# Attention with two layers per pair: the second element's weighing and both output projections moved beyond the iteration's border

**Profiler page.** How to read it: one execution, slowest core, us unless ns; L and a number is a source line. 1 busy time by engine, 2 the same in 40 slices (tenths; PEclk the granted TensorE clock), 3 DMA queues, 4 the chain that set the end, 5 groups by cost and what they waited for, 6 DMA issues and landing times.

```text
span 846.5 us, 17328 instructions
## 1 busy us (share of the span) xinstructions
PE 760.6 (90%) x5015; PEld 600.5 (71%) x5015; DVE 614.6 (73%) x1016; ACT 480.4 (57%) x1067; POOL 569.1 (67%) x770
## 2 busy tenths in 40 slices
PE   4878989999999999999999999999999999988672
PEld 3766877868686877878687786868778686867531
DVE  4665877959587795959688695859769595976633
ACT  4737475573837457484746657384655738474250
POOL 3935678594867859486775949576685948654514
PEclk9989999999999999999999999999999999999776
DMA  8224242423434242333425132342424234232410
GB/s 304 78 65 115 70 128 76 115 72 104 121 109 105 85 122 77 97 102 112 102 95 137 68 102 81 112 115 93 127 74 116 67 105 121 88 79 94 98 55 25
DMA packets 55756, 84.88 MB, mean 100 GB/s; under 512 B 9520, under 2 KB 29616, under 8 KB 55600
## 3 DMA queue, kind: packets, MB, share of 16 engines
q1 hardware_dynamic: 55008, 84.25, 34.5%
q10 hardware_dynamic: 720, 0.27, 0.2%
HBM read 24.72 MB, written 8.39 MB: 39 GB/s over the span
## 4 chain that ended last, share of the span: by engine, by line
PE 68%; SPq 12%; DMA 7%; issue 4%; DVE 3%; POOL 3%; ACT 2%; POOLq 0%; DVEq 0%; ACTq 0%
PE banks L788 13%; PE banks L879 8%; SPq L374 8%; PE banks L892 7%; DMA qstack<-mrep 5%; PE banks L826 4%; SPq L378 4%; PE banks L904 4%; PE banks L828 4%; PE banks L906 4%; PE banks L827 4%; PE banks L905 4%; PE banks L807 2%; PE banks L850 2%; PE banks L774 2%
## 5 line engine op out<-in xcount | busy, mean ns | idle before, releaser
L1526 DVE TENSOR_REDUCE maxima<-banks 128x4 f32<-128x512 f32 x256 | 161.1, 685 | 8.2 <-PE banks L850 8.2
L1187 ACT ACTIVATE prob<-banks 128x512 f32<-128x512 f32 x256 | 133.5, 633 | 4.7 <-PE banks L879 4.3
L1551 DVE RECIPROCAL dens<-dens 128x512 f32<-128x512 f32 x32 | 107.3, 3353 | 39.7 <-DMA dens<-sides 39.7
L788 PE MATMUL banks<-ta,att 128*128 128x130 f32 x1024 | 119.7, 275 | 2.9 <-POOL ta L560 2.9
L788 PEld LDWEIGHTS banks<-ta,att 128*128 128x128 f32 x1024 | 118.1, 190 | 4.9 <-POOL ta L560 3.5
L1121 ACT ACTIVATE att<-banks,negmax 128x512 f32<-128x512 f32 x128 | 87.7, 689 | 51.7 <-DVE negmax L1476 51.7
L1476 DVE TENSOR_REDUCE negmax<-banks 128x1 f32<-128x512 f32 x128 | 86.5, 687 | 28.1 <-PE banks L775 26.8
L879 PE MATMUL banks<-qstack,kstack 128*128 128x512 f32 x256 | 76.9, 418 | 21.3 <-DMA qstack<-mrep 19.6
L625 POOL TENSOR_TENSOR atl<-at,ath 128x512 fp32r<-128x512 f32 x32 | 46.6, 1455 | 66.6 <-ACT ath L1199 66.6
L553 POOL TENSOR_TENSOR ta<-ta,cb_s 128x516 f32<-128x516 f32 x64 | 76.7, 1208 | 18.9 <-ACT ta L1129 18.9
L879 PEld LDWEIGHTS banks<-qstack,kstack 128*128 128x128 f32 x256 | 47.2, 192 | 52.8 <-issue 29.6
(11 more groups left out here) (145 smaller groups left out, 2010.5 us busy)
## 6 DMA issues: line engine op xcount, KB each, us to landing
qstack<-qh SPq DMA_DIRECT2D x128, 128.0 KB, 2.3
xs<-in_x SPq DMA_DIRECT2D x16, 512.0 KB, 3.5
ys<-in_ctx SPq DMA_DIRECT2D x16, 512.0 KB, 3.4
kstack<-kph SPq DMA_DIRECT2D x128, 64.0 KB, 2.0
qstack<-ql SPq DMA_DIRECT2D x64, 128.0 KB, 2.3
dens<-sides SPq DMA_DIRECT2D x64, 128.0 KB, 2.0
out_x<-late SPq DMA_DIRECT2D x32, 256.0 KB, 2.2
kstack<-kpl SPq DMA_DIRECT2D x64, 64.0 KB, 2.0
```

The lines of the kernel that those rows point to most:

```text
L788: last = mm(o, att[:, j, n, bass.ts(m, P)], ta[:, j, n, 0:BW], start=n == 0, stop=n == KC - 1)
L1187: nc.scalar.activation(prob[:, 2 * p + odd], banks[:, slot(plan, f"st{j}{kv}")], exp_f).then_inc(sem["prob_done"], 1)
L1526: nc.vector.tensor_reduce(maxima[:, 0, :, p, :, g].rearrange("x o j -> x j o"), banks[:, slot(plan, f"mx{g}{p}")].rearrange("x (j o s) -> ...
L1551: nc.vector.reciprocal(dens[:], dens[:]).then_inc(sem["dinv_done"], 1)
```

**Old kernel.**

| | before |
|---|---|
| median of 3 runs | 848.0 us (844.47 to 851.06) |
| profiled execution, time | 848.32 us |
| profiled execution, span | 846.5 us |
| TensorE (PE) busy | 760.6 us, 90% |
| VectorE (DVE) busy | 614.6 us, 73% |
| GpSimd (POOL) busy | 569.1 us, 67% |
| ScalarE (ACT) busy | 480.4 us, 57% |
| mean granted TensorE clock | 0.973 of full speed |

**Computes.**

```python
# layer 0, per element: x, y are 128 x 512
x_q = einsum('oc,bcn->bno', w_qk, y); x_k = einsum('oc,bcn->bon', w_qk, x)
x_v = einsum('oc,bcn->bon', w_v, x) + b_v
attention = softmax(einsum('bnc,bcm->bnm', x_q, x_k), axis=-1)
attention = attention / (1e-07 + attention.sum(axis=1, keepdims=True))
x_r = relu(einsum('oc,bcn->bon', w_t, x - einsum('bcn,bnm->bcm', x_v, attention)) + b_t)
x = x + x_r
# layer 1: 32 heads in 8 groups of 4, 16 wide, 128 positions
q = x @ Wq + bq; k = y @ Wk + bk; v = y @ Wv + bv
attn = softmax(q k^T / 4 + mask)
z = (attn v) @ Wo + bo + x
out = (z - mean(z)) * rsqrt(var(z) + 1e-06) * gamma + beta
```

**Patch.** The weighing of a pair's second element (inverse_denominators and weigh_out for j = 1, with at_high and at_low behind them) and the first of its output projections are moved over the iteration's border, to the work of pair i - 2, where the second projection lay already. Residual additions, row statistics and the output's bank follow them. All orders of all engines, and the ring of banks with them, are laid out anew. No operation is added or left out.

Of the new orders the diff below shows TensorE's and VectorE's of the iteration, the start of TensorE's last part, and the moved lines of GpSimd and ScalarE; the lines of the old orders of `iteration` on TensorE and VectorE stand in the kernel above and are left out, as are the orders of the first iterations and of the DMA queue.

```diff
             RELEASE[f"r{j}"] = ("xr_done", j, 2)
-            RELEASE[f"wo{j}"] = ("res_done", j, 2 + j)
+            RELEASE[f"wo{j}"] = ("res_done", j, 3)
             for k in range(4):
...
 
             def out_project(q, plan, i, j):
                 name = f"wo{j}"
-                if isinstance(i, int) and i == 1:
+                if isinstance(q, int) and q == 0:
                     pe.wait_ge(wo_ready, 1)
                 wait(pe, "atl_done", q, j)
-                wait_slot(pe, plan, name, i, have=("atl_done", -1 - j, j))
+                wait_slot(pe, plan, name, i, have=("atl_done", -2, j))
                 o = banks[:, slot(plan, name)]
                 for g in range(G):
                     mm(o, ath[:, g], wo_h[:, g], start=g == 0, stop=False)
...
             def iteration(i, plan, s0, s1, s2, s3, masked):
                 q = i - 1
                 if s1:
+                    tva_project(i, plan, 0, 0)
                     energy(i, plan, 0, 0)
                     energy(i, plan, 0, 1)
                     energy(i, plan, 0, 2)
+                    energy(i, plan, 0, 3)
+                    energy(i, plan, 1, 0)
+                if s3:
+                    out_project(i - 2, plan, i, 0)
+                if s1:
+                    tva_project(i, plan, 0, 1)
+                    tva_project(i, plan, 0, 2)
                 if s2:
                     q_project(q, plan, i, 0)
+                    q_project(q, plan, i, 1)
                     max_scores(q, plan, i, 0, masked)
+                if s1:
+                    tva_project(i, plan, 0, 3)
+                if s2:
                     q_project(q, plan, i, 2)
+                if s1:
+                    tva_project(i, plan, 1, 0)
+                    tva_project(i, plan, 1, 1)
+                if s2:
                     max_scores(q, plan, i, 1, masked)
                     q_project(q, plan, i, 3)
                 if s1:
+                    tva_project(i, plan, 1, 2)
+                    tva_project(i, plan, 1, 3)
+                if s2:
+                    max_scores(q, plan, i, 2, masked)
+                    max_scores(q, plan, i, 3, masked)
+                if s3:
+                    out_project(i - 2, plan, i, 1)
+                if s1:
+                    ctx_transpose(i, plan, 0)
+                    ctx_transpose(i, plan, 1)
+                    energy(i, plan, 1, 1)
+                    energy(i, plan, 1, 2)
+                if s0:
+                    z_project(i, plan, 0)
+                if s1:
+                    energy(i, plan, 1, 3)
+                if s2:
+                    max_spread(q, plan, i)
+                if s1:
+                    attend(i, plan, 0, 0)
+                    attend(i, plan, 0, 1)
+                if s2:
+                    scores(q, plan, i, 0, 0, masked)
+                    scores(q, plan, i, 0, 1, masked)
+                    scores(q, plan, i, 0, 2, masked)
+                    scores(q, plan, i, 0, 3, masked)
+                    scores(q, plan, i, 0, 4, masked)
+                if s1:
+                    kv_project(i, plan, "k", 0, "k_ps")
+                if s2:
+                    scores(q, plan, i, 0, 5, masked)
+                    scores(q, plan, i, 0, 6, masked)
+                    scores(q, plan, i, 0, 7, masked)
+                if s0:
+                    z_project(i, plan, 1)
+                if s2:
+                    residual_transpose(q, plan, i, 0)
+                    values(q, plan, i, 0, 0)
+                    values(q, plan, i, 0, 1)
+                    scores(q, plan, i, 1, 0, masked)
+                    scores(q, plan, i, 1, 1, masked)
+                    scores(q, plan, i, 1, 2, masked)
+                    scores(q, plan, i, 1, 3, masked)
+                if s1:
+                    kv_project(i, plan, "v", 1, "v_ps")
+                if s2:
+                    scores(q, plan, i, 1, 4, masked)
+                    scores(q, plan, i, 1, 5, masked)
+                if s1:
+                    attend(i, plan, 1, 0)
+                    attend(i, plan, 1, 1)
+                if s2:
+                    scores(q, plan, i, 1, 6, masked)
+                    residual_transpose(q, plan, i, 1)
+                    scores(q, plan, i, 1, 7, masked)
+                    values(q, plan, i, 1, 0)
+                    values(q, plan, i, 1, 1)
+                if s1:
+                    v_transpose(i, plan)
...
+            def last_iteration(i, plan, s0, s1, s2, s3, masked):
+                q = i - 1
+                if s3:
+                    out_project(i - 2, plan, i, 0)
+                if s2:
+                    q_project(q, plan, i, 0)
+                    q_project(q, plan, i, 1)
+                    max_scores(q, plan, i, 0, masked)
+                    q_project(q, plan, i, 2)
+                    q_project(q, plan, i, 3)
+                    max_scores(q, plan, i, 1, masked)
+                    max_scores(q, plan, i, 2, masked)
+                    max_scores(q, plan, i, 3, masked)
+                if s3:
+                    out_project(i - 2, plan, i, 1)
+                if s2:
+                    max_spread(q, plan, i)
...
+                if s1:
+                    add_bias(i, 0, 0)
+                    add_bias(i, 0, 1)
+                if s3:
+                    at_low(i - 2, 1)
+                if s1:
+                    scale_values(i, 0)
+                    add_bias(i, 1, 0)
+                    add_bias(i, 1, 1)
...
+                if s3 and (s1 or s2):
+                    scale_shift(i - 2, 1)
+                if s2:
+                    at_low(q, 0)
+                if s1:
+                    x2_low(i, 0)
+                if s2:
+                    residual_bias(q, 1)
...
+                    tva_raw(i, plan, 0, 2)
                 if s2:
                     q_high(q, plan, 1)
+                if s3:
+                    at_high(i - 2, 1)
+                if s1:
...
                     exp_scores(q, plan, 1, 7)
                     keep_sums(q, plan, 1, 0)
+                    at_high(q, 0)
                     keep_sums(q, plan, 1, 1)
-                    at_high(q, 0)
-                if s1:
...
                 if s1:
                     energy_max(i, plan, 0, 0)
                     energy_max(i, plan, 0, 1)
                     energy_max(i, plan, 0, 2)
+                    energy_max(i, plan, 0, 3)
+                if s3:
+                    inverse_denominators(i - 2, 1)
+                    residual_add(i - 2, plan, 0)
+                if s1:
+                    energy_max(i, plan, 1, 0)
+                if s3:
+                    weigh_out(i - 2, 1)
                 if s2:
                     q_low(q, plan, 0)
                 if s1:
+                    row_inverse(i, 0)
+                if s3:
+                    row_statistics(i - 2, 0)
                 if s2:
                     score_max(q, plan, 0, 0)
                     score_max(q, plan, 0, 1)
+                    q_low(q, plan, 1)
                     score_max(q, plan, 0, 2)
                     score_max(q, plan, 0, 3)
+                    q_low(q, plan, 2)
                     score_max(q, plan, 1, 0)
                     score_max(q, plan, 1, 1)
                     score_max(q, plan, 1, 2)
+                    score_max(q, plan, 1, 3)
                     q_low(q, plan, 3)
                     score_max(q, plan, 2, 0)
                     score_max(q, plan, 2, 1)
                     score_max(q, plan, 2, 2)
                     score_max(q, plan, 3, 0)
                     score_max(q, plan, 3, 1)
                     score_max(q, plan, 3, 2)
+                if s3:
+                    residual_add(i - 2, plan, 1)
+                if s2:
                     score_max(q, plan, 3, 3)
+                if s3:
+                    row_statistics(i - 2, 1)
+                if s2:
                     max_split(q)
                 if s1:
                     ctx_low(i, plan, 0)
                 if s2:
                     max_rows(q, plan)
                 if s1:
+                    energy_max(i, plan, 1, 1)
+                if s3:
+                    root_guess(i - 2)
+                if s1:
+                    energy_max(i, plan, 1, 2)
+                    energy_max(i, plan, 1, 3)
+                    ctx_low(i, plan, 1)
+                if s0:
+                    z_low(i, plan, 0)
+                if s1:
+                    row_inverse(i, 1)
+                    layer0_out(i, plan, 0)
+                    k_low(i, plan)
+                if s0:
+                    z_low(i, plan, 1)
+                if s2:
+                    inverse_denominators(q, 0)
+                    weigh_out(q, 0)
+                if s1:
+                    layer0_out(i, plan, 1)
...
```

More of the change, by code:

```diff
@@ L440, in iteration @@
                     stack_q(q)
-                    stack_maxima(q)
                 if load_next:
@@ L444, in iteration @@
                 if s2:
```

(166 more changed lines are left out.)

165 lines of the change are left out of this document (17 added, 148 removed), and 36 rows, old and new, of tables (FIRST_WIDE_USES, LAST_WIDE_USES, WIDE_USES).

**Forecast.** TensorE was taken to bound the kernel, busy 49.97 of 52 us. Terms of -17 us (maxima's transfer), -3 us (last pair) and +3 us (stretch of the maxima) summed to -17 us: 831 us, range 812 to 853 us.

**After the run.** New time over old: 0.942, so faster.

The changed kernel takes 799.7 us against 849.5 us (medians of four runs each); the ratio is 0.942, with a 95% interval of 0.938 to 0.947. The profiled execution's span goes from 846.5 to 795.0 us.

What follows compares the result with a forecast made beforehand.

Steps and rivals of the forecast that it cites:

- Only its waits, about 2 us in 52, can move: TensorE mid-run, busy 49.97 of 52 us with unchanged work per pair: only its waits and the two ends can move.
- The transfer of the maxima, -17 us: First scores' wait on the row maxima's transfer, 19.6 us in all: 1.4 us more cover removes nearly all, -17 us.
- VectorE's longer list in the stretch of the maxima, +3 us: Maxima stretch: VectorE gets 5.8 us more, TensorE some 4 us; late banks cost TensorE 0.2 us a pair, +3 us.
- VectorE as the limit of that stretch: Maxima stretch: TensorE waits 2 us a pair for VectorE, +13 us net, 861 us; slower by over 1% got 0.16.
- The last pair, -3 us: Wait of 4.8 us on the maxima's split, taken for the last pair's: an output projection now comes ahead, -3 us.

Runs made afterwards that it cites:

- the first try with less cover: Changed kernel with the first attention block ahead of the maxima's spread, two energies and a z projection behind it, VectorE's context split earlier: 854.6 us, 1.007 of before.

**Why the prediction was wrong.**

The direction was right; the size was not. 831 us was forecast, with 812 us as the lower bound, and 799.7 us was measured: 50 us less than before, not 17.

**The main cause of the outcome.** TensorE does the same work, but loses less time between its calls: 2.84 us a pair instead of 6.13, out of 48.68 us before and 45.39 us after. The largest part, 2.0 of the 3.3 us, lies between the last scores for the row maxima and the end of the first scores proper. While TensorE needs the maxima there, it now has 9.80 us of other work in place of 4.93, and the loss falls from 2.99 to 0.96 us. With 2.8 us of that work taken out again, the second projection, the loss there goes back to 2.6 us, and that is the whole of the 1.6 us that a pair then takes more (826.1 us in all). The other moves are needed in this layout: with VectorE's reciprocal and weighing put back over the border a pair takes 2.4 us more (835.7 us in all), with the first projection put back 5.8 us more (880.7 us, of which 1.6 us a pair are a lower clock), and in both the added loss lies outside that stretch. These losses add up to far more than the gain of 3.3 us, so they can't be read as shares of it.

**"Only its waits, about 2 us in 52, can move": the step that failed.** The shown idle time was taken for all that could be won. By the starts of the matmuls 6.1 us of a pair's 48.7 were lost before. The larger part of it was shown as busy, because a matmul of 512 columns is shown 0.39 us long and the next could start 0.23 us after it: a wait is hidden until it is longer than the difference. The shown idle time fell from 2.0 to 0.3 us a pair, which is half of the gain; in the same 52 us the number of matmuls rose by 5.8%, from 345 to 365. The Trainium skill, Perfetto Trace Analysis, "Identifying the Most-Contended Engine", says that the busy share of matmuls isn't a good measure of how near TensorE is to its limit, and names the busy time of the weight loads as one of two better ones. This trace agrees: in these 52 us the weight loads go from 39.96 to 42.05 us, by 5.2%, matmul busy time only by 3.5%.

**The transfer of the maxima, -17 us: the mechanism of this term was wrong too.** The wait of 19.6 us of the first scores on that transfer was read as time that comes back once it is covered. With the transfer and its wait taken out of the kernel before, whole, a pair takes 48.69 us, as with it, and 7 us come back at the ends alone. A wait for a bank that VectorE frees takes its place at once (1.33 us); with that bank freed early as well only 0.43 us a pair is gained, and ScalarE's exponentials of the scores start as late after the spread as before, 4.28 against 4.22 us. In the changed kernel, cover shortened by 1.05 us costs 0.25 us a pair; the transfer itself was 0.8 us quicker there, so this run doesn't price cover alone. SyncE's queue is a further chain that ends at this place in the kernel before:

```profile
410.38 2.49 SPq L378 DMA_DIRECT2D qstack<-ql  x4
...
412.48 0.28 DVE L1547 CAST mrep<-banks 128x128 fp32r<-128x128 f32 x1
...
412.92 0.64 SPq L384 DMA_DIRECT2D qstack<-mrep  x1
```

SyncE issues the queries' rows in twelve calls back to back, the last four of them here, and the transfer right behind them, 0.16 us after VectorE has its data ready. By these rows an earlier spread alone could have brought the transfer forward by some 0.2 us at most. The new order moves all of these: energies and their maxima come ahead of the spread, a projection lies in front of them, and behind the spread lies attention, whose inputs are long ready and whose banks the first five scores don't take.

**VectorE's longer list in the stretch of the maxima, +3 us.** The forecast had TensorE lose 0.2 us a pair more there, since VectorE gets a reciprocal and four operations in addition. The list grew as said, but the loss in that stretch fell, from 1.97 to 1.15 us a pair. TensorE's shown waits there, for VectorE's maxima and for the low parts of the queries, go from 8.3 to 1.9 us in all. The reciprocal now starts right behind the first four maxima of energies, without a wait, and the second projection gives VectorE time to finish the last maxima: with that projection taken out of the gap, TensorE waits 0.9 us a pair for them. VectorE as the limit of that stretch, which the prediction named as the strongest way to the other side, did not come.

**The last pair, -3 us.** The wait of 4.8 us on the split of the maxima was rightly put there, and it is gone; the pair's interval fell by 7.0 us, 3.7 more than that of a pair in the middle. This term came out near its size.

**What stays open.** Of the 3.3 us, 1.3 lie outside the stretch around the spread, most of it in steps of 0.1 to 0.4 us at many calls; no run takes them apart, and their cause stays open. Not all of it need be waits: the projections of k and of v took 1.54 us each in every pair before and take 1.43 us after, with no wait shown at either. A part of the new order that would gain by itself in the kernel before was not found: the runs on that kernel take waits away, they don't move work in.

**What to carry to other kernels.**

When an engine looks almost fully busy, measure the distance from start to start of its instructions against the same instruction at full pace: what is lost between them is about the most that a new order can win, and the shown idle time may be a third of it, as here. Before putting a price on a wait, look for what would hold the same instruction if the wait were gone: the bank it writes, that bank's reader, and the next engine in the chain. In a tight pipeline of several engines, moves that look like separate gains are one layout; undoing one of them can cost more than all of them brought, as here 5.8 us against 3.3.

**What the runs showed of the hardware.**

TensorE's clock can fall in the middle of a loop, at waits of one to two microseconds. In the first try with less cover TensorE stands 0.96 and then 1.69 us, with two scores between. Waits of that run in TensorE's timeline:

```profile
372.49 0.71 PE L875 MATMUL banks<-qstack,kstack 128*128 128x512 f32 x2 [0.96 <-DMA qstack<-mrep]
...
374.89 1.71 PE L875 MATMUL banks<-qstack,kstack 128*128 128x512 f32 x3 [1.69 <-DVE ta L1496]
```

And its windows (PE busy first, the granted clock behind POOL's):

```profile
373.00:374.00 1.00, 0.20 (x1) 0.00 (x0) 0.36 (x3) 1.00 (x4) 0.77 (x5) 1.00 0.00 0
374.00:375.00 1.00, 0.11 (x1) 0.14 (x1) 0.96 (x5) 0.46 (x1) 0.94 (x1) 0.63 0.00 0
...
380.00:381.00 1.00, 1.00 (x4) 0.80 (x3) 0.00 (x0) 1.00 (x3) 0.00 (x0) 0.50 0.00 0
381.00:382.00 1.00, 1.00 (x10) 0.65 (x12) 0.00 (x0) 1.00 (x3) 0.00 (x0) 0.96 0.00 0
```

The clock falls during the second wait and is at the lower of its two levels, 1.2 instead of 2.4 GHz, for 6.8 us here, and for about half as long in most other pairs, though TensorE is busy again from 375 us on. The k projection behind it takes 2.28 us there on the average of the pairs, instead of 1.43 us. So such a pair pays twice for its waits. The Trainium skill, TensorE: Matmul & The Clock Gate, Part 1, says that the low clock is the resting state and that activity releases it; these rows agree. Neither the kernel before nor the one after shows it in the middle of the run. Nor does every wait of this length bring it: with VectorE's weighing put back TensorE stood some 2.05 us in one piece in each pair, and the granted clock was 1.00 from 205 to 781 us.

A transfer of 64 KB that is needed soon took longer close behind a large load: 3.51 us from issue to use 0.96 us after a load of 512 KB was issued, 2.74 us at 2.01 us after it, and 2.79 us in the kernel before, where that load is issued after it. No run moves the load alone, so that the load is the reason is a reading of these three.
